# Products of weights and attention vectors on TensorE, odd score-block copies on VectorE, early loads and issue order changed

## The diff under test

- `dots1` and `dots5` (8 steps on VectorE) are gone, with the spreading of their vectors. For each of the 8 pairs of weight tiles, TensorE transposes the weights (`wt`, 4 transposes), ScalarE copies them out of PSUM (`wcopy`), TensorE multiplies them with the attention vectors as 2-column operands (`wdot`, 4 matmuls) and VectorE copies the 4 resulting columns (`wa`). `dots0` stays. The columns of the last GAT, finished last of the VectorE setup before, come now before the splits of Wq to W2.
- `x` of slot 1 is loaded ahead of `adj`; each W1 head has its own semaphore; the attention vectors of L1 are loaded into another tile and turned in a step of their own; VectorE forms epsilon plus variance and the negated mean of the first normalisation, which GpSimd did.
- In L3 the copy out of PSUM of every odd step (16 of 32 in all) moves from ScalarE (`spvals`) to VectorE (`spcopy`).
- The ranks are refitted, now one number per kind of step and slot (the tables are cut below), with altered assumed durations and arrivals, so the order of all engines changes; spare transposes: 142 before, 117 after, in other places. The output stores share one semaphore.

```diff
@@ -75,58 +76,111 @@
 
 SETUP = -1
 SET_STEPS = {
-    "D": [("adjf", 0), ("dots0", 0), ("lo0", 0), ("mask", 0)] + [("dots1", h) for h in range(H1)] +
-         [("wlo", 2), ("wlo", 3), ("wlo", 4), ("wlo", 5), ("wlo", 6), ("bob", 0), ("bias", 0)] +
-         [("dots5", c) for c in range(H1)] + [("cols5", 0)],
-    "A": [("acols", 0), ("split0", 0), ("whi", 0), ("split1", 0), ("split1", 1), ("split1", 2), ("split1", 3),
-          ("arows5", 0), ("whi", 2), ("whi", 3), ("whi", 4), ("whi", 5), ("whi", 6), ("whi", 7), ("acols", 1), ("gbet", 0)] +
-         [("split5", c) for c in range(H1)],
-    "P": [("aturn", 0), ("spread", 0), ("wturn", 0)] + [("spread", 1 + h) for h in range(H1)] + [("spread", 5)] +
+    "D": [("dots0", 0), ("lo0", 0), ("adjf", 0), ("mask", 0), ("deg", 0)] + [("wa", n) for n in range(H1)] +
+         [("cols1", 0)] + [("wa", H1 + n) for n in range(H1)] + [("cols5", 0)] + [("wlo", 2), ("wlo", 3), ("wlo", 4), ("wlo", 5), ("wlo", 6), ("bob", 0), ("bias", 0)],
+    "A": [("acols", 0), ("split0", 0), ("acols", 2)] + [x for h in range(H1) for x in (("wcopy", h), ("split1", h))] +
+         [("whi", 0)] + [x for h in range(H1) for x in (("wcopy", H1 + h), ("split5", h))] +
+         [("whi", n) for n in range(2, 8)] + [("acols", 1), ("gbet", 0)],
+    "P": [("aturn", 0), ("spread", 0), ("aturn", 2)] + [x for n in range(H1) for x in (("wt", n), ("wdot", n))] +
+         [("wturn", 0)] + [x for n in range(H1, 2 * H1) for x in (("wt", n), ("wdot", n))] +
          [("wturn", n) for n in range(2, 8)] + [("aturn", 1), ("bvo", 0), ("brows", 0), ("brows", 1)],
     "G": [("lo1", h) for h in range(H1)] + [("lo5", c) for c in range(H1)],
 }
-SET_TIMES = {"adjf": 335, "dots0": 1640, "lo0": 675, "mask": 1720, "wlo": 650, "lo1": 1280, "dots1": 1580,
-             "bias": 728, "dots5": 1620, "cols5": 324, "bob": 335, "split0": 520, "whi": 478, "split1": 520,
-             "split5": 520, "wturn": 434, "bvo": 1590, "lo5": 1225, "acols": 75, "arows5": 478, "gbet": 478,
-             "aturn": 150, "spread": 434, "brows": 434}
+SET_TIMES = {"adjf": 335, "dots0": 1640, "lo0": 675, "mask": 480, "deg": 1260, "wlo": 650, "lo1": 1280, "wa": 110, "cols1": 300,
+             "bias": 900, "cols5": 324, "wt": 480, "wdot": 480, "wcopy": 478, "bob": 335, "split0": 520, "whi": 478, "split1": 520,
+             "split5": 520, "wturn": 480, "bvo": 1590, "lo5": 1225, "acols": 75, "gbet": 478,
+             "aturn": 150, "spread": 480, "brows": 480}
 STEPS.update({name: (e, SET_TIMES[name], SET_TIMES[name] + 110) for e in SET_STEPS for name, _ in SET_STEPS[e]})
 
-ARRIVE = {"adjf": 5900, "split0": 4100, "dots0": 4100, "split1": 12500, "dots1": 12500, "split5": 17600, "dots5": 17600,
-          "bvo": 22800}
-ARRIVE_TURN = {0: 5900, 2: 18400, 3: 19000, 4: 19700, 5: 21000, 6: 21000, 7: 22200}
-ARRIVE_ROWS = (3400, 23000)
-ARRIVE_X = (3250, 7100, 8300, 23500)
+ARRIVE = {"adjf": 8800, "split0": 4900, "dots0": 4900, "split5": 16800, "bvo": 21300}
+ARRIVE_W1 = (9900, 10900, 11700, 13500)
+ARRIVE_TURN = {0: 8800, 2: 17500, 3: 18600, 4: 19300, 5: 20700, 6: 20700, 7: 21400}
+ARRIVE_ROWS = (3400, 21300, 5600)
+ARRIVE_X = (3850, 7100, 10500, 22600)
+
+
+COPY_ON_D = {(s, h) for s in range(SLOTS) for h in range(H3) if h % 2}
 
...
-FAVOUR = (-13313501, 11548393, -7814977, -4943717)
-URGENT = {"expo": 61232658, "self": 57896729, "eturn": 37868318, "x1": 36941560, "down": 31086569,
...
+FAVOUR = (-38344133, -11992659, -5876647, -5195524)
+NONE = (0,) * SLOTS
+URGENT = {"x2": (56548431, 44888896, 4661205, 32280149),
+          "self": (55008891, 74214603, 57527282, 66883536),
...
+    def copied(h):
+        return "spcopy" if (s, h) in COPY_ON_D else "spvals", h
...
-        add(("score", h), ("smax", h - 1) if h else ("put", 0), ("put", 1) if h == H3 // 2 else None, ("spvals", h - 2) if h > 1 else None)
+        add(("score", h), ("smax", h - 1) if h else ("put", 0), ("put", 1) if h == H3 // 2 else None, copied(h - 2) if h > 1 else None)
         add(("smax", h), ("score", h), ("smax", h - 1) if h else ("v", 0), ("sprob", h - 2) if h > 1 else None)
         add(("sprob", h), ("smax", h), ("spturn", h - 1) if h else None)
         add(("spturn", h), ("sprob", h), ("smax", h + 1) if h + 1 < H3 else None,
-            (("spturn", h - 1) if h % 2 else ("smix", h // 2 - 1)) if h else ("v", 0))
-        add(("spvals", h), ("spturn", h))
+            (("spturn", h - 1) if h % 2 else ("smix", h // 2 - 1)) if h else ("v", 0),
+            copied(h - 1) if h == H3 - 1 else None)
+        add(copied(h), ("spturn", h))
         if h % 2:
-            add(("smix", h // 2), ("spvals", h), ("vs", 0), ("put", 1))
+            add(("smix", h // 2), copied(h), copied(h - 1), ("vs", 0), ("put", 1))
     add(("rinv", GATS), ("sprob", H3 - 1))
-    add(("oturn", 0), ("rinv", GATS), ("spvals", H3 - 1))
+    add(("oturn", 0), ("rinv", GATS), copied(H3 - 1))
     add(("oT", 0), ("oturn", 0))
     add(("onorm", 0), ("oT", 0), ("smix", H3 // 2 - 1))
...
-        return chain[x] + (URGENT.get(st[0], 0) + FAVOUR[s] if s != SETUP else SET_FAVOUR.get(st[0], 0)) + \
+        return chain[x] + (URGENT.get(st[0], NONE)[s] + FAVOUR[s] if s != SETUP else SET_FAVOUR.get(st[0], 0)) + \
...
-WARM = {(SETUP, "aturn", 0): 27, (SETUP, "wturn", 0): 12, (0, "proj", 0): 8, (1, "pturn", 0): 23,
-        (SETUP, "wturn", 4): 13, (2, "pturn", 5): 3, (1, "down", 0): 3, (1, "spturn", 0): 5, (1, "score", 2): 1,
-        (2, "score", 0): 2, (0, "score", 2): 4, (3, "score", 2): 1, (3, "spturn", 1): 16, (3, "spturn", 5): 10,
-        (3, "score", 7): 5, (0, "spturn", 7): 9}
-SPARE = {("turn", LN0): (1, 0, ("proj", 0)), ("turn", LN1): (0, 0, ("proj", 1)), ("turn", LN2): (1, 0, ("msg", 0)),
+WARM = {(SETUP, "aturn", 0): 11, (SETUP, "spread", 0): 3, (SETUP, "aturn", 2): 7, (0, "turn", 0): 9,
+        (0, "proj", 0): 11, (SETUP, "wdot", 3): 2, (1, "proj", 1): 3, (3, "mix", 0): 4, (0, "msg", 0): 17,
+        (1, "score", 2): 6, (3, "nbr", 0): 7, (1, "spturn", 3): 9, (2, "spturn", 3): 6, (0, "spturn", 0): 1,
+        (0, "spturn", 2): 3, (0, "spturn", 4): 2, (3, "score", 6): 3, (3, "score", 7): 7, (0, "oturn", 0): 6}
+SPARE = {("mix", 0): (1, 0, ("turn", LN1)), ("mix", 5): (1, 0, ("eturn", H1)), ("mix", 1): (1, 0, ("dst", 3)),
+         ("mix", 2): (0, 0, ("dst", 4)), ("mix", 3): (1, 0, ("mix", 4)), ("mix", 4): (0, 0, ("proj", 5)),
+         ("turn", LN0): (1, 0, ("proj", 0)), ("turn", LN1): (0, 0, ("proj", 1)), ("turn", LN2): (1, 0, ("msg", 0)),
          ("turn", LN3): (0, 0, ("q", 0)), ("dst", 0): (1, 0, ("pturn", 0)), ("dst", 5): (1, 0, ("pturn", 5)),
          ("eturn", H1): (0, 0, ("up", 0)), ("up", 0): (1, 0, ("down", 0)), ("down", 0): (0, 0, ("turn", LN2)),
          ("nbr", 0): (1, 0, ("turn", LN3)), ("smix", 0): (0, 3 * P, ("smix", H3 // 2 - 1)), ("wo", 0): (0, 0, None)}
...
                 load_x(0)
                 load("W0", (raw0, tiles(W0)))
+                load_x(1)
                 load("adj", (adji, tiles(adj)))
-                load_x(1)
                 load_x(2)
-                load("W1", *((raw1[:, h, :, :], tiles(W1[h])) for h in range(H1)))
+                for h in range(H1):
+                    sp.dma_start(raw1[:, h, :, :], tiles(W1[h])).then_inc(w1_in[h], 16)
                 load("W5", (raw5[:, :, :], tiles(WO1)))
                 for n, w in (("Wq", Wq), ("Wk", Wk), ("Wv", Wv)):
                     load(n, (raw[n], tiles(w)))
...
 
                     pool.wait_ge(stats[s], n + 1)
-                    pool.tensor_tensor(NM[s][:, :], zero[:, :], MV[s][:, :, 0], ALU.subtract)
-                    pool.tensor_scalar(VE[s][:, :], MV[s][:, :, 1], EPS, 1.0, ALU.add, ALU.mult)
-                    pool.drain()
+                    if n != LN0:
+                        pool.tensor_tensor(NM[s][:, :], zero[:, :], MV[s][:, :, 0], ALU.subtract)
+                        pool.tensor_scalar(VE[s][:, :], MV[s][:, :, 1], EPS, 1.0, ALU.add, ALU.mult)
+                        pool.drain()
                     pool.tensor_tensor(RS[s][:, :], VE[s][:, :], minus_half[:, :], ALU.pow)
                     pool.drain()
...
-                for row, v in ((0, a0s), (K, a0d), (AO_ROW, aO1)):
-                    act.dma_start(arow[row:row + (2 * K if row == AO_ROW else K), :],
-                                  v.rearrange("(t p) -> t p", p=P)).then_inc(w_in["a0"], 16)
-                act.dma_start(arow[A1_ROW:A1_ROW + 4 * H1, :], a1.rearrange("h (t p) -> (h t) p", p=P)).then_inc(w_in["a0"], 16)
+                def as_rows(v):
+                    return v.rearrange("(t p) -> t p", p=P)
+
+                for row, v in ((0, a0s), (K, a0d)):
+                    act.dma_start(arow[row:row + K, :], as_rows(v)).then_inc(w_in["a0"], 16)
+                act.dma_start(late_arow[0:4 * H1, :], a1.rearrange("h (t p) -> (h t) p", p=P)).then_inc(w_in["a1"], 16)
+                act.dma_start(late_arow[AO_ROW - A1_ROW:A_ROWS - A1_ROW, :], as_rows(aO1)).then_inc(w_in["a1"], 16)
 
                 def acols(_, n):
 
```

(177 more changed lines are left out.)

71 lines of the change are left out of this document (30 added, 41 removed), and 6 rows, old and new, of the table STEPS.

## What the kernel has to compute

```python
# x: (32, 256, 256), adj: (256, 256); four pre-norm residual graph layers
h = relu(layernorm(x)); x = x + L0(h)   # one dense graph-attention (GAT) layer
h = relu(layernorm(x)); x = x + L1(h)   # 4 GAT heads -> elu -> GAT over W_out -> elu -> FFN -> layernorm
h = relu(layernorm(x)); x = x + L2(h)   # message passing: deg * (x Wi^T + b) + adj @ (x Wj^T)
h = relu(layernorm(x)); x = x + L3(h)   # masked attention, 8 heads of 32, output projection

# a GAT layer (L0, each head of L1, the last GAT of L1)
Wh = h @ W
e = leaky_relu((Wh @ a_src)[:, :, None] + (Wh @ a_dst)[:, None, :])
out = softmax(where(adj > 0, e, -big)) @ Wh
# the kernel takes Wh @ a as h @ (W @ a); W @ a is independent of the batch and is computed once per core

# L3, per head
p = softmax(where(adj > 0, q @ k.T / sqrt(32), -inf)); out = p @ v
```

## The kernel as it stood

| What | us |
|---|---|
| time before, median of 3 runs (lowest to highest) | 277.84 (277.15 to 278.07) |
| the profiled execution's own time | 277.57 |
| its span on the slowest core (all cores: 272.6 to 275.8) | 275.8 |
| PE busy / DVE busy / ACT busy / POOL busy on that core | 250.5 / 198.1 / 186.1 / 85.8 |

### Its profile

How to read it: one execution, slowest core, us unless ns; L and a number is a source line. 1 busy time by engine, 2 the same in 40 slices (tenths; PEclk the granted TensorE clock), 3 DMA queues, 4 the chain that set the end, 5 groups by cost and what they waited for, 6 DMA issues and landing times.

```text
span 275.8 us, 5476 instructions; the slowest of 8 cores (272.6 to 275.8 us)
## 1 busy us (share of the span) xinstructions
PE 250.5 (91%) x1778; PEld 216.0 (78%) x1778; DVE 198.1 (72%) x678; ACT 186.1 (67%) x487; POOL 85.8 (31%) x160
## 2 busy tenths in 40 slices
PE   7779989999789998999999889899798999989885
PEld 7668878888677796799897788798677987777663
DVE  1798983598889987896685757786777867755343
ACT  1487966775598868757746735454667889888880
POOL 2280141600325041242268543586433300000000
PEclk9999999999799999799999999999999999999999
DMA  6993000000000000000000000007680077241002
GB/s 171 281 297 94 1 2 1 0 4 0 0 0 1 2 1 2 1 0 2 0 0 2 1 0 2 0 1 152 130 179 2 0 166 171 66 99 40 1 2 76
DMA packets 10706, 13.48 MB, mean 49 GB/s; under 512 B 1169, under 2 KB 7350, under 8 KB 10678
## 3 DMA queue, kind: packets, MB, share of 16 engines
q1 hardware_dynamic: 10630, 13.12, 18.9%
q10 hardware_dynamic: 48, 0.01, 0.0%
HBM read 5.79 MB, written 1.05 MB: 25 GB/s over the span
## 4 chain that ended last, share of the span: by engine, by line
PE 31%; DVE 29%; ACT 13%; issue 12%; DVEq 5%; POOL 3%; DMA 2%; SPq 2%; POOLq 1%; ACTq 0%
DVE LG L1098 5%; DVE LG L1089 5%; PE bankA L1325 4%; PE bankB L1410 4%; PE bankB L1552 3%; PE bankB L1562 3%; ACT PLAIN L868 3%; PE bankB L1325 3%; PE bankA L1426 3%; DMA STACKS<-PARTS 2%; SPq L693 2%; DVE junk L960 2%; DVE EL L960 2%; PE bankB L1423 2%; ACT PR L882 2%
## 5 line engine op out<-in xcount | busy, mean ns | idle before, releaser
L768 POOL TENSOR_TENSOR STACKS<-EL,STACKS 128x256 fp32r<-128x256 f32 x24 | 19.2, 821 | 55.5 <-ACT STACKS L915 55.5
L868 ACT ACTIVATE PLAIN<-LG,NMX 128x256 f32<-128x256 f32 x48 | 23.9, 504 | 4.0 <-DVE NMX L1098 3.6
L1098 DVE CUSTOM_DVE_ANT_0 LG<-LG,LK 128x256 f32<-128x256 f32 x48 | 21.3, 484 | 4.3 <-ACT LK L860 3.3
L837 ACT ACTIVATE HN<-PLAIN,NMR,RS 128x256 f32<-128x256 f32 x32 | 17.5, 595 | 9.8 <-POOL NMR L737 9.7
L860 ACT ACTIVATE LK<-LG 128x512 f32<-128x512 f32 x24 | 15.1, 629 | 11.7 <-DVE LG L1089 11.7
L1410 PE MATMUL bankB<-ident,PR 128*128 128x128 f32 x128 | 18.8, 277 | 3.4 <-DVE SMX L1238 2.7
L732 POOL TENSOR_TENSOR NM<-zero,MV 128x2 f32<-128x2 f32 x20 | 4.1, 204 | 53.6 <-DVE MV L1058 53.6
L894 ACT ACTIVATE PT<-bankB 128x512 f32<-128x512 f32 x32 | 18.9, 593 | 2.1 <-PE bankB L1410 2.1
L1410 PEld LDWEIGHTS bankB<-ident,PR 128*128 128x128 f32 x128 | 14.0, 140 | 6.8 <-issue 5.0
L1423 PE MATMUL bankB<-PT,UNDER 128*128 128x256 f32 x64 | 17.7, 427 | 0.8 <-ACT PT L894 0.7
L1238 DVE CUSTOM_DVE_ANT_0 LG<-bankB,mask 128x256 f32<-128x256 f32 x32 | 12.2, 421 | 8.2 <-PE bankB L1513 8.2
(11 more groups left out here) (239 smaller groups left out, 814.1 us busy)
## 6 DMA issues: line engine op xcount, KB each, us to landing
STACKS<-PARTS SPq DMA_DIRECT2D x48, 128.0 KB, 2.5
PLAIN<-in_x SPq DMA_DIRECT2D x4, 256.0 KB, 6.0
UNDER<-in_L_gnn_W_heads SPq DMA_DIRECT2D x4, 256.0 KB, 7.4
UNDER<-in_L_gnn_W_out SPq DMA_DIRECT2D x1, 1024.0 KB, 10.4
out_dram<-UNDER SPq DMA_DIRECT2D x4, 256.0 KB, 2.2
UNDER<-in_L_gnn_W SPq DMA_DIRECT2D x1, 512.0 KB, 8.3
UNDER<-in_L_gnn_W SPq DMA_DIRECT2D x1, 256.0 KB, 3.9
LK<-in_adj SPq DMA_DIRECT2D x1, 256.0 KB, 5.5
```

Source lines behind the costliest of these rows:

```text
L768: ins = pool.tensor_tensor(EQ[s][:, c * H1 + e, :], EL[s][:, c, :], ER[s][:, e * K + c, :].bitcast(f32), ALU.subtract)
L837: ins = act.activation(HN[s][:, t, :], src[s][:, t, :], f, bias=NMR[s][:, t:t + 1], scale=RS[s][:, t:t + 1])
L868: ins = act.activation(PR[s][:, t, :], LG[s][:, t, :], ACT.Exp, bias=NMX[s][:, t:t + 1], scale=-1.0, accum_out=SUM[g % 2][s][:, t:t + 1])
L1098: ins = dve.tensor_tensor_reduce(out=LG[s][:, t, :], in0=LG[s][:, t, :], in1=LK[s][:, t, :], scale=-SLOPE[g], scalar=3.0e38, op0=ALU.add, ...
```

## Measured

New time over old: 0.9942, so faster.

The changed kernel takes 276.58 us (median of 10 runs, lowest 275.63) against 277.79 us before; the ratio is 0.9942, 95% interval 0.9926 to 0.9958, so 1.6 us or 0.6% faster (0.0058 x 277.8; the plain medians differ by 1.2 us). The forecast was 5.0 us. One of the ten runs took 302 us, with the cores of one die at a mean clock of 0.82 to 0.87; the ratio leaves it out. The profiled execution of after took 276.73 us; its cores span 271.8 to 274.9 us.

What follows compares the result with a forecast made beforehand. The prediction took TensorE, busy 250.5 of 275.8 us, to bound the kernel, its busy time hiding waits. It summed 277.8 - 3.5 (dot products) - 1.5 (score copies) to 272.8 us, between 267.5 and 277.5.

Steps and rivals of the forecast that it cites:

- the main exchange: Setup before the slots: dot products leave VectorE, partly replaced by TensorE work; 3.5 us counted as gained early.
- The second term of the forecast: Last stage: 16 copies of 0.59 us leave ScalarE, 9.5 us in all, some 3 us in the closing slots; 1.5 us counted.
- the dot products are 16 us of VectorE work and hold about 8 us of the chain, and 3.5 us are gained after TensorE's part is paid: Early VectorE work: 32 of 36 reductions removed, at 417 + 83 ns each, 16 us; 3.5 us counted as gained.
- TensorE gains 5 us of work, and fewer spare transposes give back 3 us: TensorE: 32 transposes and 32 two-column matmuls replace 20 spreading transposes, plus 5 us; 25 fewer spare transposes return about 3 us.
- VectorE is relieved where the slots crowd it, and ScalarE has room for the added copies: Reductions ending at 68.6 us leave VectorE, eight small copies add about 1 us; ScalarE gains 8 copies, 4.7 us, minus one.
- moving 16 copies off ScalarE gives 1.5 us: Last stage: ScalarE, fullest beside TensorE at 13.15 of 15 us from 240 to 255, loses 9.5 us of copies; 1.5 us counted.
- the refitted order counts for nothing sure: Order of all engines: the refitted order, like the moved warm-up, was counted at nothing sure.
- The strongest way to the other side: TensorE, full from 50 to 70 us, chains added work and waits; fitted order meets other arrivals: 280 us; slower 0.09.

## Review

### Why the prediction had the direction right and the size three times too large

The prediction was 272.8 us: 3.5 us gained by taking the dot products off VectorE, 1.5 us by taking score copies off ScalarE, nothing counted for the refitted order and the warm-up. Measured: 276.58 us, 1.6 us faster by the ratio of 0.9942.

**Main cause.** The prediction let the main exchange gain 3.5 us, but its two sides nearly cancel. With the 32 reductions taken off VectorE and only a small copy in the place of each four, the kernel before went from 277.65 to 274.28 us, 3.3 us. With the transposes, two-column products and copies that replace them left out of the changed kernel, it went from 276.58 to 273.68 us, 2.9 us (2.3 us by the ratios), although every core then lost clock. What remains of 3.3 us is half a microsecond to one; it is a rough figure, since the two runs have different orders. At an equal granted clock nothing may remain: the first run gives 2.5 to 3.0 us, the second some 4. The second term of the forecast, 1.5 us for copies of score blocks moved from ScalarE to VectorE, does not show: the last stage grew from 61.8 to 63.4 us, with one L3 step of 32 more in it.

**Step: the dot products are 16 us of VectorE work and hold about 8 us of the chain, and 3.5 us are gained after TensorE's part is paid.** This is the step that failed. The work was mis-sized first: the prediction added the durations of the instructions (32 x 0.5 us), but they overlap and a reduction starts every 0.35 us, so VectorE is busy 11.7 us with them. Leaving them out gave 3.3 us before any cost, so the 3.5 us that were booked after all costs left nothing to pay the costs with. A share of the chain was no price here: about 8 us of it were worth 3.3 us.

**Step: TensorE gains 5 us of work, and fewer spare transposes give back 3 us.** Mis-sized. Each two-column product of f32 is two matmul instructions, 64 in all for 8.0 us, where 3.5 us (32 x 0.11) had been counted; with the transposes 12.9 us came and 2.8 us of spreading went (4.9 to 2.1 us on core 6), net plus 10.1 us. The spare transposes fell from 19.8 to 17.6 us, 2.2 us. So by these lines TensorE got 8 us more where 2 us were counted; its whole busy time rose by 4.3 to 4.9 us, as other lines took less, which is not told apart. Two moving columns cost about as much as 128: in the chain of core 6 eight such instructions took 0.79 to 1.04 us, 0.10 to 0.13 each, and four transposes 0.45 to 0.50 us, 0.11 to 0.13 each. Both load a weight of 128 columns; a load lasts 192 ns for the products and 140 ns for the transposes in the trace. The Trainium skill, page "TensorE: Matmul & The Clock Gate", section "LDWEIGHTS (loading the stationary operand)", says that the load goes by the columns of the stationary operand, divided by 1.2 in ns, which makes an estimate of 107 ns for 128 columns. The f32 loads in the trace are longer than that, and differ at the same 128 columns, so here the measured ones count.

**Step: VectorE is relieved where the slots crowd it, and ScalarE has room for the added copies.** The busy time went that way (VectorE 14.3 instead of 16.9 us from 50 to 70 us). But an engine that runs a fixed list takes a wait for another engine into it: VectorE stood still 6.4 us in front of the small copies of the products, each behind a chain of transposes on TensorE, a 0.59 us copy on ScalarE and the products.

**Step: moving 16 copies off ScalarE gives 1.5 us.** No such gain shows in the last stage as a whole. ScalarE's busy time fell by 5.8 us there, TensorE's stayed (54.8 and 55.5 us), and the stage became 1.6 us longer. A copy takes 0.69 us on VectorE against 0.59 us on ScalarE. Done alone in the old order, the move cost 3.4 us; undone in the new order, this cost 4.6 us. That ScalarE was the fullest beside TensorE in one stretch did not show that it held up the end. How much the move is worth with an order fitted to each side was not tried.

**Step: the refitted order counts for nothing sure.** This left a large term open. The changed kernel's steps under the old rank numbers took 296.4 us. At an equal granted clock (0.994) that is still 14 us over the changed kernel. A part of this loss may come from the new setup steps, which had no number of their own there. So the old numbers do not fit the changed steps; what a refit of the kernel before, without the moved work, would give was not tried.

**What the measured 1.6 us are.** Compared by granted clock, the changed kernel is 0.4 to 1.3 us shorter than the one before at three of four levels and 0.5 us longer at one. The rest is the clock: in the profiled execution of before TensorE fell to 1.2 GHz for 3.4 us or more near 107 to 110 us on seven of eight cores, near 71 us on four, behind stretches in which it was partly idle (1.6 of 3 us busy from 69 to 72 us on core 3); after the change four of eight cores kept full clock to 270 us. That clock alone can give as much was shown by adding 37 spare transposes to the kernel before, with nothing else moved: 276.38 us, ratio 0.9950, and a granted clock of 1.00 on all cores where those pieces had been. What gives the part at an equal clock is open: the earlier load of slot 1's `x`, the separate semaphores of the W1 heads, the two operations of the first normalisation on VectorE and the order were not tried one by one. The Trainium skill, page "TensorE: Matmul & The Clock Gate", section "What's actually happening", says that the gate follows how busy TensorE has been; the runs agree in the two levels (a granted clock of 0.50 and of 1.00) and in that filling waits raised the mean clock from 0.991 to 0.997. Chance has a part in it: in one execution of the changed kernel cores of 0.988 and of 1.000 stood side by side.

The strongest way to the other side that the prediction named was that the added TensorE work, with its waits on ScalarE copies, enters TensorE's own chain. This did happen, though before 50 us and not in the full stretch from 50 to 70 us that it named, where TensorE's busy time stayed (19.97 and 19.64 us). It took back the gain instead of turning it into a loss.

### What to carry to other kernels

When work moves to the engine that sets the pace, price both sides in instructions of the machine and by the spacing of their starts: here a two-column f32 product was two instructions of 0.10 to 0.13 us each, about as much as a transpose of 128 columns, and reductions recorded with 0.5 us came every 0.35 us. Do not take a share of the chain of waits for a gain: leave the suspected work out once and measure, since 11.7 us of busy time and 8 us of chain were worth 3.3 us here. In a kernel of fixed lists, judge a move only with the order refitted, and compare cores at an equal granted clock, level by level without leaving one out, because filling waits with spare matmuls gave as much here as the change itself.

### What the runs showed that was not expected

- In the profiled execution of after four cores fell to 1.2 GHz from about 33 us, for 3.4 or 6.8 us, and four did not. The one with 6.8 us (core 5) spanned 274.9 us where full-clock cores spanned 271.8 to 272.2 us. That piece followed a stretch in which TensorE was busy 2.34 of 3 us:

```profile
30.00:33.00 3.00, 2.34 (x20) 1.92 (x18) 2.70 (x12) 2.73 (x9) 1.53 (x4) 1.00 0.00 0
33.00:36.00 3.00, 3.00 (x13) 2.64 (x13) 0.81 (x5) 2.11 (x4) 2.57 (x6) 0.55 0.00 0
36.00:40.00 4.00, 4.00 (x16) 3.24 (x14) 1.88 (x6) 1.03 (x2) 0.72 (x2) 0.50 0.00 0
```

  In it TensorE is busy all the time and does fewer instructions: 16 in 4 us at 0.50. Busy time alone does not show the lost clock; the count and the clock column do. Core 6 of the same execution was busy as little there (2.35 of 3 us) and kept full clock; why the one fell and the other not stays open.
- A VectorE subtraction of 16 columns (line 1083) took 1.16 us, where one of the same size later (line 1104) took 0.18 us. It lies beside a GpSimd operation that starts 0.15 us before it. The timeline of after's core 5, VectorE's piece and then GpSimd's (start, us):

```profile
24.82 1.16 DVE L1083 TENSOR_TENSOR a1w<-WA,a1w 128x16 fp32r<-128x16 f32 x1
```

```profile
24.67 1.28 POOL L786 TENSOR_TENSOR w1l<-UNDER,w1h 128x512 fp32r<-128x512 f32 x1 [3.59 <-ACT w1h L884]
```

  They end within 0.04 us of each other (25.98 and 25.95). Whether the one holds up the other was not tried apart.
